# GpSimd's passes in the two row attentions of a graph-and-expert network handed to VectorE and ScalarE

## The chip, the cores and the metric

The kernel runs on one core of one Trainium2 chip. The metric is the device time of one execution in microseconds. VectorE, ScalarE, TensorE, GpSimd and SyncE are called DVE, ACT, PE, POOL and SP in the rows; PEld is TensorE's weight load.

## What is computed

A network of eight layers over 4096 nodes with 128 features: four graph layers, each followed by an expert layer, every one preceded by a layernorm and added to its input. The change concerns the second and the third graph layer, which are dense attentions over a 4096 x 4096 adjacency matrix:

```
# second graph layer ("leaky", tiles l1a_*)
Wh = x @ W;  e = leaky_relu((Wh @ a[:128])[:, None] + (Wh @ a[128:])[None, :], 0.2)
e = where((adj > 0) | eye, e, -9e15);  out = softmax(e, axis=1) @ Wh
# third graph layer ("scaled", tiles l2a_*)
logits = where(adj != 0, adj * (x @ H_v)[None, :], min)
e = where(adj != 0, exp(logits - max), 0);  out = (e / (sum(e) or 1)) @ x
```

## The kernel before

Both attentions run in `row_attention_stage` (L894), 32 tiles t of 128 rows, each tile 128 x 4096 in fp32. A holds four tiles of the adjacency matrix, L two tiles of logits, PT one tile of transposed weights in eight pieces of 512 columns. `row` (a copy in every partition of the part of the logit that depends on the column) lies in the tile x_normedT; for the leaky kind it is written by line L1207 in `second_graph_layer`. R holds the values and a column of ones, so that a product with R gives the sum of weights too.

The order of the work is written out by hand, one program for each engine, tied by counting semaphores; every engine takes its own instructions strictly in the order of the program, in a loop over groups of four tiles (q = 0 to 3).

SP (L943) loads tile t+4 into A once tile t's place is given back (`a_used`).

The leaky kind. VectorE for tile t: `stage_a(t+1)`, `stage_c(t)`, `stage_o(t-2)`. stage_a puts the diagonal in (L957), turns the tile into 0 or -1e30 (L959, one pass), adds `row` with a running maximum (L961, one pass, CUSTOM_DVE_ANT_0 in the rows), and makes the row constants c1, c2, c3 (L964 to L973); the last one counts `masked`. ScalarE's `stage_b` (L1071) then writes 0.2 A + c2 to L (4096 columns), and `raise_half` (L1082) relu(0.8 A + c3) to the second half of A. stage_c (L996) takes the maximum of A + c1 and L for the first half of the columns, GpSimd (L1051) adds A to L for the second half; when both are done PE may begin the tile. stage_o (L1004, L1013) divides by the sum and adds to x.

The scaled kind. VectorE for tile t: `stage_o(t-2)`, `make_mask(t+2)` (L990, one pass, 0 or -1e30 as bf16), `stage_a(t+1)`. GpSimd (L1057) multiplies the tile by `row` once its mask is made; stage_a (L980) waits for that product and for a free L, and adds the mask with a running maximum. ScalarE's `stage_b` (L1076) is the exponential in four pieces.

Both kinds. TensorE transposes four 128 x 128 blocks of L into one of four PSUM banks (L1128), eight such steps a tile; ScalarE copies each bank of 512 columns to PT (L1095, Exp for the leaky kind); TensorE multiplies four blocks of PT with R (L1142, two MATMUL records for each), two steps behind the transposes (LAG), and runs the lag out at the end of each group of four tiles. `l_free` gives an L back when its last block is transposed, after a wait of TensorE for its own work; `out_full` does the same for the finished product.

Of the kernel before, what the change touches and what calls it, by code (L numbers as in the profile page):

```python
# [893 lines left out]
def row_attention_stage(core, kind, adj, row, own, R, tag):  # L894

# [3 lines left out]
    AB, LB, NB, LAG, BANKS = 4, 2, T // GT, 2, 4  # L911
    HALF = N // 2
    with ExitStack() as mine:
# [3 lines left out]
        top, c1, c2, c3 = (sb(name, [P, AB]) for name in ("top", "c1", "c2", "c3"))  # L917
        den = sb("den", [P, 2])
        if not leaky:
            mask = mine.enter_context(nc.sbuf_tensor(tag + "_mask", [P, 2, N], BF16))  # L920
        landed = [core.sem(f"{tag}landed{i}") for i in range(AB)]
        a_used = [core.sem(f"{tag}a_used{i}") for i in range(AB)]
        mask_made = core.sem(tag + "mask_made")
        rows_scaled = core.sem(tag + "rows_scaled")
        masked = core.sem(tag + "masked")
        b_done = core.sem(tag + "b_done")
        raised = core.sem(tag + "raised")
        pool_used = core.sem(tag + "pool_used")
# [8 lines left out]
        with nc.Block() as block:  # L937
            @block.sync
            def _(sp):
                with sp.Fori(0, T // AB) as it:  # L940
                    for q in range(AB):
                        sp.wait_ge(a_used[q], it * 2 + 2)
                        sp.dma_start(A[:, q:q + 1, :], src[:, ds(it * AB + q, 1), :]).then_inc(landed[q], 16)  # L943

            @block.vector
            def _(dve):
                for q in range(AB):
                    dve.sem_inc(a_used[q], 2)
                dve.sem_inc(out_read, 2)

                def stage_a(it, q):
                    t, l = it * AB + q, q % LB
                    a = A[:, q, :]
                    if leaky:
                        dve.wait_ge(landed[q], it * 16 + 16)
                        diag = A[:, q:q + 1, ds(t * P, P)]
                        nc.vector.tensor_tensor(diag, diag, core.ident[:, :].unsqueeze(1), ALU.max)  # L957
                        dve.drain()
                        nc.vector.tensor_scalar(a, a, 0.0, -BIG, ALU.is_le, ALU.mult)  # L959
                        dve.drain()  # L960
                        nc.vector.tensor_tensor_reduce(a, a, row[:, :], 1.0, -3.0 * BIG, ALU.add, ALU.max,  # L961
# [9 lines left out]
                        nc.vector.tensor_scalar(c3[:, q:q + 1], own[:, ds(t, 1)], 0.8, None, ALU.mult)  # L971
                        dve.drain()
                        nc.vector.tensor_tensor(c1[:, q:q + 1], own[:, ds(t, 1)], c1[:, q:q + 1],  # L973
                                                ALU.subtract).then_inc(masked, 1)
                    else:
                        dve.wait_ge(rows_scaled, t + 1)
                        dve.wait_ge(l_free, t + 1)
                        nc.vector.memset(top[:, q:q + 1], 0.0)
                        dve.drain()
                        nc.vector.tensor_tensor_reduce(L[:, l, :], a, mask[:, q % 2, :], 1.0, -3.0 * BIG, ALU.add,  # L980
                                                       ALU.max, top[:, q:q + 1])
                        dve.drain()
                        nc.vector.tensor_scalar(c1[:, q:q + 1], top[:, q:q + 1], -0.1 * BIG, -1.0, ALU.max,
                                                ALU.mult).then_inc(masked, 1)
                        dve.sem_inc(a_used[q], 2)

                def make_mask(it, q):

# [1055 lines left out]
```

## Time and profile before

| | |
|---|---|
| time, median of 3 runs | 6275.61 us (6275.13 to 6277.38) |
| profiled execution, span from first to last instruction | 6285.4 us (its own time is not given apart from the span) |
| busy, share of the span | PE 79%, DVE 70%, PEld 54%, ACT 39%, POOL 35% |
| granted TensorE clock, mean | 0.871 |
| bytes moved by DMA | 286.53 MB |

The leaky attention lies between about 816 us (first load issued) and 1333 us of the span, the scaled one between about 4737 and 5317 us. Shares over the whole span say little of either; the rows below are read stage by stage. A busy time of PE is that of pipelined records with modelled ends. A pair such as "x8" in a row of the timeline is a merged run of instructions, the number in brackets is the idle time of the engine before it and what ended it.

### The profile page before, as it was taken

To read this page: it belongs to the slowest core of one execution; us is meant where nothing else is said; L and a number is where in the kernel's file an instruction comes from. 1 tells how busy PE (TensorE), PEld (TensorE's weight loads), DVE (VectorE), ACT (ScalarE), POOL (GpSimd) and SP (SyncE) were. 2 spreads that over 40 slices of the span, in tenths; PEclk is the share of its full clock that TensorE was granted. 3 is DMA by queue.
4 is the path that set the end of the run, shared out by engine and by line. 5 is a ranking of instruction groups with operands and counts; after the bars stand their busy time and mean duration, and the time that the engine had idled before them with its cause. 6 is when DMAs were issued, how large, how long until landed. Compare 5 with 4: busy or idle time off the path is not lost. (4 is left out here: it accounts for less than half of the span.)

```text
span 6285.4 us, 90476 instructions
## 1 busy us (share of the span) xinstructions
PE 4984.9 (79%) x28912; PEld 3372.7 (54%) x28912; DVE 4423.3 (70%) x6465; ACT 2437.2 (39%) x3267; POOL 2224.9 (35%) x1196
## 2 busy tenths in 40 slices
PE   6797868778888778887888877888835776878899
PEld 2596657754444444443444443444524676578576
DVE  8605679978787688786888868888658987621544
ACT  1003456653444434443444444444414454400322
POOL 0000023324666336664366652666504553000100
PEclk9898989977899779898789987899857988889899
DMA  0380033300000000000000000000003331066000
GB/s 20 130 293 21 0 144 136 133 17 1 1 1 1 1 1 1 1 1 1 1 1 1 1 1 1 1 1 1 1 0 134 120 124 59 0 228 227 1 0 13
DMA packets 36141, 286.53 MB, mean 46 GB/s; under 512 B 5989, under 2 KB 16797, under 8 KB 19197
## 3 DMA queue, kind: packets, MB, share of 16 engines
q1 hardware_dynamic: 35837, 282.82, 12.4%
q8 instruction: 149, 2.44, 0.2%
q14 instruction: 155, 1.27, 0.1%
HBM read 280.71 MB, written 2.10 MB: 45 GB/s over the span
## 5 line engine op out<-in xcount | busy, mean ns | idle before, releaser
L1710 POOL TENSOR_TENSOR l1f_Plow<-l1f_PT 128x1024 f16<-128x1024 f32 (+4 forms) x1096 | 1712.6, 1585 | 1491.5 <-ACT l1f_PT L1689 1489.6
L1785 DVE TENSOR_REDUCE l1f_pm<-banks 128x1 f32<-128x512 f32 (+3 forms) x2304 | 1389.4, 640 | 438.4 <-PE banks L1566 326.8
L1689 ACT ACTIVATE l1f_PT<-banks 128x1024 f32<-128x1024 f32 (+4 forms) x1408 | 1113.6, 810 | 1079.1 <-PE banks L1593 832.8
L1566 PE MATMUL banks<-l1f_kT,l1f_qT 96*128 96x512 f16 (+3 forms) x2304 | 902.9, 400 | 385.5 <-DVE l1f_pm L1785 371.5
L1611 PE MATMUL banks<-l1f_PT,l1f_V 128*97 128x512 bf16 (+3 forms) x2304 | 909.4, 397 | 17.0 <-ACT l1f_oT L1673 17.0
L1611 PE MATMUL banks<-l1f_Plow,l1f_V 128*97 128x512 f16 (+3 forms) x2304 | 876.2, 386 | 0.0
L1593 PE MATMUL banks<-l1f_qT,l1f_kT 99*128 99x512 f16 (+3 forms) x2304 | 723.2, 390 | 0.0
L1566 PEld LDWEIGHTS banks<-l1f_kT,l1f_qT 96*128 96x128 f16 x2304 | 249.9, 109 | 718.4 <-DVE l1f_pm L1785 519.7
L1710 DVE TENSOR_TENSOR l1f_Plow<-l1f_PT 128x1024 f16<-128x1024 f32 (+4 forms) x312 | 493.8, 1599 | 33.8 <-ACT l1f_PT L1689 28.4
L1611 PEld LDWEIGHTS banks<-l1f_PT,l1f_V 128*97 128x97 bf16 x2304 | 305.4, 133 | 262.4 <-issue 71.7
L1611 PEld LDWEIGHTS banks<-l1f_Plow,l1f_V 128*97 128x97 bf16 x2304 | 309.0, 134 | 210.5 <-issue 53.7
L1142 PE MATMUL banks<-l2g_R,l2a_PT 128*128 128x129 f32 x2048 | 303.5, 296 | 115.6 <-ACT l2a_PT L1095 109.5
L980 DVE CUSTOM_DVE_ANT_0 l2a_L<-l2a_A,l2a_mask 128x4096 f32<-128x4096 f32 x32 | 385.3, 12041 | 4.6 <-issue 1.6
L1057 POOL TENSOR_TENSOR l2a_A<-l2a_A,x_normedT 128x4096 f32<-128x4096 f32 x32 | 283.8, 8869 | 268.1 <-DVEq L991 268.1
L1142 PEld LDWEIGHTS banks<-l2g_R,l2a_PT 128*128 128x128 f32 x2048 | 272.6, 207 | 135.3 <-ACT l2a_PT L1095 128.9
L1593 PEld LDWEIGHTS banks<-l1f_qT,l1f_kT 99*128 99x128 f16 x2304 | 222.6, 103 | 189.8 <-issue 40.2
L1051 POOL TENSOR_TENSOR l1a_L<-l1a_A,l1a_L 128x2048 f32<-128x2048 f32 x32 | 176.0, 5501 | 364.2 <-ACT l1a_A L1082 364.2
L1142 PE MATMUL banks<-l1g_R,l1a_PT 128*128 128x129 f32 x2048 | 290.6, 289 | 12.2 <-PE banks L1128 9.3
L1142 PEld LDWEIGHTS banks<-l1g_R,l1a_PT 128*128 128x128 f32 x2048 | 266.3, 203 | 21.2 <-issue 16.7
L167 ACT ACTIVATE x_normedT<-x_normed 128x2048 f32<-128x2048 f32 x16 | 30.6, 1910 | 627.8 <-DVE x_normed L137 627.8
L1681 ACT ACTIVATE l1f_qT<-banks 3x512 f16<-3x512 f32 x128 | 75.5, 590 | 486.5 <-PE banks L1577 486.5
L1128 PE MATMUL banks<-ident,l1a_L 128*128 128x128 f32 x1024 | 165.8, 290 | 113.7 <-DVE l1a_L L996 77.5
(403 smaller groups left out, 7990.1 us busy)
## 6 DMA issues: line engine op xcount, KB each, us to landing
l0a_at<-adjT_dram SPq DMA_DIRECT2D x32, 2048.0 KB, 9.8
l1a_A<-adj_dram SPq DMA_DIRECT2D x32, 2048.0 KB, 7.9
l2a_A<-adj_dram SPq DMA_DIRECT2D x32, 2048.0 KB, 8.0
l3a_at<-adjT_dram SPq DMA_DIRECT2D x32, 2048.0 KB, 8.0
l3f_w<-L_ffn_w_dram SPq DMA_DIRECT2D x2, 1364.0 KB
out_dram<-x_nat SPq DMA_DIRECT2D x1, 2048.0 KB, 8.7
l2f_w<-L_ffn_expert_w_dram SPq DMA_DIRECT2D x3, 384.0 KB, 5.1
l0f_w<-L_ffn_W_dram SPq DMA_DIRECT2D x1, 1024.0 KB, 5.5
```

The lines of the kernel that those rows point to most:

```text
L980: nc.vector.tensor_tensor_reduce(L[:, l, :], a, mask[:, q % 2, :], 1.0, -3.0 * BIG, ALU.add, ALU.max, top[:, q:q + 1])
L1051: nc.gpsimd.tensor_tensor(half, A[:, q, HALF:N], half, ALU.add).then_inc(pool_used, 1)
L1057: nc.gpsimd.tensor_tensor(A[:, q, :], A[:, q, :], row[:, :], ALU.mult).then_inc(rows_scaled, 1)
L1128: last = nc.tensor.transpose(core.psum[b % BANKS][:, r * P:(r + 1) * P], L[:, q % LB, j * P:(j + 1) * P], core.ident[:, :])
L1142: last = nc.tensor.matmul(core.psum[6 + q % 2][:, 0:D + 1], PT[:, b, r * P:(r + 1) * P], R[:, j, :], start=(j == 0), stop=(j == T - 1))
L1566: last = nc.tensor.matmul(bank[:, 0:width], h.qT[0:STACK, e, (sg * GT + r) * P:(sg * GT + r + 1) * P], h.kT[0:STACK, c * GW:c * GW + width ...
L1593: last = nc.tensor.matmul(bank[:, lo:GW], h.kT[:, j * P:(j + 1) * P], h.qT[:, e, sg * GW + lo:(sg + 1) * GW], start=True, stop=not diag)
L1611: last = nc.tensor.matmul(core.psum[7][0:VW, lo:GW], h.V[:, j, :], part[:, k % SLOTS, jj, lo:GW], start=(j == 0 and part is h.Phigh), stop ...
L1681: nc.scalar.activation(h.qT[STACK:STACK + 3, e, sg * GW:(sg + 1) * GW], ring_bank(x)[STACK:STACK + 3, :], ACT.Copy).then_inc(s["mt_read"], 1)
L1689: last = nc.scalar.activation(h.PT[:, k % SLOTS, jj, lo:GW], core.banks[:, b + jj.start:b + jj.stop, lo:GW], ACT.Exp, scale=ROOT)
L1710: last = eng.tensor_tensor(h.Plow[:, k % SLOTS, jj, lo:GW], h.PT[:, k % SLOTS, jj, lo:GW], h.Phigh[:, k % SLOTS, jj, lo:GW], ALU.subtract)
L1785: nc.vector.tensor_reduce(h.pm[:, r, c:c + 1], ring_bank(x)[:, 0:width], AX.X, ALU.max).then_inc(s["m_read"], 1)
```

## The change

GpSimd does nothing in either attention any more.

Leaky kind: A becomes a flag, 1 for an absent edge and 0 else. ScalarE makes it for the second half of the columns (`find_absent`, relu(1 - 3.4e38 A)), two tiles ahead, between its second and third copy out of PSUM; VectorE waits for that (`absent`) at the head of stage_a and makes the first half. The diagonal is multiplied by `off` = 1 - identity. `row` is written as 2^-64 of itself (L1207), and the pass of L961 becomes (row - A) * 2^64 with the running maximum. c3 and `raise_half` go; stage_c does both halves of the columns on VectorE, each of which counts `l_ready`.

Scaled kind: mask, product with `row` and sum with maximum are three passes of VectorE in stage_a, one tile ahead; one mask tile instead of two; stage_o moves behind stage_a; the exponential goes in two halves of 2048 columns, each of which counts `l_ready`.

Both: transposes, copies and products go by pairs of banks: eight blocks a step, four steps a tile, one copy of 1024 columns out of two banks (`take_turned`), LAG 1; TensorE may begin a tile when its first half of L is ready.

```diff
+TINY = 2.0 ** -64
+HUGE = 3.4e38
...
-    AB, LB, NB, LAG, BANKS = 4, 2, T // GT, 2, 4
+    AB, LB, NB, NP, LAG = 4, 2, T // GT, T // GT // 2, 1
...
-                        sp.wait_ge(a_used[q], it * 2 + 2)
+                        sp.wait_ge(a_used[q], it + 1)
...
                 def stage_a(it, q):
                     t, l = it * AB + q, q % LB
                     a = A[:, q, :]
+                    dve.wait_ge(landed[q], it * 16 + 16)
                     if leaky:
-                        dve.wait_ge(landed[q], it * 16 + 16)
+                        dve.wait_ge(absent, t + 1)
+                        nc.vector.tensor_scalar(A[:, q, 0:HALF], A[:, q, 0:HALF], 0.0, None, ALU.is_le)
+                        dve.drain()
                         diag = A[:, q:q + 1, ds(t * P, P)]
-                        nc.vector.tensor_tensor(diag, diag, core.ident[:, :].unsqueeze(1), ALU.max)
+                        nc.vector.tensor_tensor(diag, diag, off[:, :].unsqueeze(1), ALU.mult)
                         dve.drain()
-                        nc.vector.tensor_scalar(a, a, 0.0, -BIG, ALU.is_le, ALU.mult)
-                        dve.drain()
-                        nc.vector.tensor_tensor_reduce(a, a, row[:, :], 1.0, -3.0 * BIG, ALU.add, ALU.max,
+                        nc.vector.tensor_tensor_reduce(a, row[:, :], a, 1.0 / TINY, -3.0 * BIG, ALU.subtract, ALU.max,
                                                        top[:, q:q + 1])
...
-                        nc.vector.tensor_scalar(c3[:, q:q + 1], own[:, ds(t, 1)], 0.8, None, ALU.mult)
-                        dve.drain()
...
                     else:
-                        dve.wait_ge(rows_scaled, t + 1)
+                        nc.vector.tensor_scalar(mask[:, :], a, 0.0, -BIG, ALU.is_equal, ALU.mult)
+                        dve.drain()
                         dve.wait_ge(l_free, t + 1)
-                        nc.vector.memset(top[:, q:q + 1], 0.0)
+                        nc.vector.tensor_tensor(a, a, row[:, :], ALU.mult)
                         dve.drain()
-                        nc.vector.tensor_tensor_reduce(L[:, l, :], a, mask[:, q % 2, :], 1.0, -3.0 * BIG, ALU.add,
+                        nc.vector.tensor_tensor_reduce(L[:, l, :], a, mask[:, :], 1.0, -3.0 * BIG, ALU.add,
                                                        ALU.max, top[:, q:q + 1])
-                        dve.drain()
+                        dve.drain().then_inc(a_used[q], 1)
...
                 def stage_c(it, q):
                     t, l = it * AB + q, q % LB
                     dve.wait_ge(b_done, t + 1)
-                    nc.vector.scalar_tensor_tensor(L[:, l, 0:HALF], A[:, q, 0:HALF], c1[:, q:q + 1], L[:, l, 0:HALF],
-                                                   ALU.add, ALU.max).then_inc(l_ready, 1)
+                    for h in range(2):
+                        cols = slice(h * HALF, (h + 1) * HALF)
+                        last = nc.vector.scalar_tensor_tensor(L[:, l, cols], A[:, q, cols], c1[:, q:q + 1], L[:, l, cols],
+                                                              ALU.add, ALU.max).then_inc(l_ready, 1)
                     dve.drain().then_inc(a_used[q], 1)
...
-            @block.gpsimd
...
             @block.scalar
             def _(act):
-                act.sem_inc(copied, BANKS)
+                act.sem_inc(copied, 2)
+
+                def find_absent(it, q):
+                    act.wait_ge(landed[q], it * 16 + 16)
+                    nc.scalar.activation(A[:, q, HALF:N], A[:, q, HALF:N], ACT.Relu, scale=-HUGE,
+                                         bias=1.0).then_inc(absent, 1)
...
+                        part = L[:, l, piece * HALF:(piece + 1) * HALF]
+                        nc.scalar.activation(part, part, ACT.Exp, bias=c1[:, q:q + 1]).then_inc(l_ready, 1)
+
+                def take_turned(it, q, b):
+                    n = (it * AB + q) * NP + b
+                    act.wait_ge(turned, n + 1)
+                    act.wait_ge(used, n + 1)
+                    nc.scalar.activation(PT[:, 2 * b:2 * b + 2, :], core.banks[:, 2 * (b % 2):2 * (b % 2) + 2, :],
+                                         ACT.Exp if leaky else ACT.Copy).then_inc(copied, 1)
...
+                        if leaky:
+                            if ahead:
+                                stage_b(*coming, 0)
+                            take_turned(it, q, 0)
+                            take_turned(it, q, 1)
+                            if not (last and q >= AB - 2):
+                                find_absent(*after)
+                            take_turned(it, q, 2)
+                            take_turned(it, q, 3)
+                        else:
+                            take_turned(it, q, 0)
+                            take_turned(it, q, 1)
+                            if ahead:
+                                stage_b(*coming, 0)
+                            take_turned(it, q, 2)
+                            if ahead:
+                                stage_b(*coming, 1)
+                            take_turned(it, q, 3)
...
+                    steps = [(q, b) for q in range(AB) for b in range(NP)]
...
-                            if b == 0:
-                                pe.wait_ge(l_ready if leaky else b_done, t + 1)
-                                if leaky:
-                                    pe.wait_ge(pool_used, t + 1)
-                            pe.wait_ge(copied, t * NB + (b + 1))
-                            for r in range(GT):
+                            if b % 2 == 0:
+                                pe.wait_ge(l_ready, t * 2 + (b // 2 + 1))
+                            pe.wait_ge(copied, t * NP + (b + 1))
+                            for r in range(2 * GT):
...
-                            pe.wait_ge(copied, t * NB + (b + 1 + BANKS))
-                            for r in range(GT):
-                                j = b * GT + r
+                            pe.wait_ge(copied, t * NP + (b + 3))
+                            for r in range(2 * GT):
+                                j = b * 2 * GT + r
...
-                                             ACT.Copy).then_inc(dst_in, 1)
+                                             ACT.Copy, scale=TINY).then_inc(dst_in, 1)
```

## Rows read from the trace of the kernel before

**Rows 1.** Busy us by windows: leaky, scaled attention; columns stretch, length, engines, clock.

```profile
816.00:1336.00 520.00, 391.75 (x3072) 371.95 (x3072) 444.89 (x384) 328.44 (x327) 176.03 (x32) 0.89 0.35 129
4737.00:5325.00 588.00, 406.07 (x3072) 378.86 (x3072) 502.97 (x291) 275.14 (x385) 283.80 (x32) 0.88 0.31 115
```

**Rows 2.** Timeline, DVE, start of the leaky attention (start us, length us).

```profile
824.00 0.29 DVE L957 TENSOR_TENSOR l1a_A<-l1a_A,ident 128x128 f32<-128x128 f32 x1 [8.91 <-DMA l1a_A<-adj_dram]
824.38 2.29 DVE L959 TENSOR_SCALAR l1a_A<-l1a_A 128x4096 f32<-128x4096 f32 x1
```

**Rows 3.** Tile l1a_c: duration ns min/median/max, first and last start us.

```profile
L973 DVE TENSOR_TENSOR l1a_c<-l1g_own,l1a_c x32: 158/160/4526, 832.1 to 1299.2; 128x1 f32<-128x1 f32 x32
...
L996 DVE SCALAR_TENSOR_TENSOR l1a_L<-l1a_A,l1a_c,l1a_L x32: 2336/2346/6668, 844.4 to 1307.0; 128x2048 f32<-128x2048 f32 x32
```

**Rows 4.** Tile l2a_A, the same columns.

```profile
L1057 POOL TENSOR_TENSOR l2a_A<-l2a_A,x_normedT x32: 8803/8872/8887, 4747.9 to 5271.4; 128x4096 f32<-128x4096 f32 x32
L980 DVE CUSTOM_DVE_ANT_0 l2a_L<-l2a_A,l2a_mask x32: 4426/12460/12870, 4759.2 to 5288.5; 128x4096 f32<-128x4096 f32 x32
```

**Rows 5.** Timeline, end of the scaled attention, POOL and DVE.

```profile
5254.49 8.87 POOL L1057 TENSOR_TENSOR l2a_A<-l2a_A,x_normedT 128x4096 f32<-128x4096 f32 x1 [8.21 <-DVEq L991]
...
5254.78 12.87 DVE L980 CUSTOM_DVE_ANT_0 l2a_L<-l2a_A,l2a_mask 128x4096 f32<-128x4096 f32 x1
...
5267.73 0.15 DVE L983 TENSOR_SCALAR l2a_c<-l2a_top 128x1 f32<-128x1 f32 x1
...
5269.01 2.29 DVE L990 TENSOR_SCALAR l2a_mask<-l2a_A 128x4096 bf16<-128x4096 f32 x1
...
5288.53 4.43 DVE L980 CUSTOM_DVE_ANT_0 l2a_L<-l2a_A,l2a_mask 128x4096 f32<-128x4096 f32 x1
```

**Rows 6.** Tile l2a_c, the same columns.

```profile
L983 DVE TENSOR_SCALAR l2a_c<-l2a_top x32: 153/153/155, 4772.1 to 5293.0; 128x1 f32<-128x1 f32 x32
```

**Rows 7.** Groups by line and form, DVE: busy us, mean ns.

```profile
L1933 DVE TENSOR_TENSOR x_normed<-x_normed,l1w_ng 128x4096 f32<-128x4096 f32 x1 | 4.4, 4425 | 0.1
```

**Rows 8.** Timeline, DVE: last row of leaky; first and last of scaled.

```profile
1332.90 0.35 DVE L1013 SCALAR_TENSOR_TENSOR x_nat<-banks,l1a_den,x_nat 128x128 f32<-128x128 f32 x1
...
4745.46 2.30 DVE L990 TENSOR_SCALAR l2a_mask<-l2a_A 128x4096 bf16<-128x4096 f32 x1 [14.15 <-DMA l2a_A<-adj_dram]
...
5316.92 0.35 DVE L1013 SCALAR_TENSOR_TENSOR x_nat<-banks,l2a_den,x_nat 128x128 f32<-128x128 f32 x1
```

**Rows 9.** Timeline, PE in the leaky attention.

```profile
1000.82 1.06 PE L1142 MATMUL banks<-l1g_R,l1a_PT 128*128 128x129 f32 x8
1002.16 0.65 PE L1128 MATMUL banks<-ident,l1a_L 128*128 128x128 f32 x4 [0.28 <-PE banks L1142]
1002.64 1.06 PE L1142 MATMUL banks<-l1g_R,l1a_PT 128*128 128x129 f32 x8
1003.54 0.60 PE L1128 MATMUL banks<-ident,l1a_L 128*128 128x128 f32 x4
```

**Rows 10.** Timeline, PE in the leaky attention, after an idle stretch.

```profile
1107.11 1.11 PE L1128 MATMUL banks<-ident,l1a_L 128*128 128x128 f32 x4 [5.39 <-DVE l1a_L L996]
1108.01 1.93 PE L1142 MATMUL banks<-l1g_R,l1a_PT 128*128 128x129 f32 x8
1109.73 0.90 PE L1128 MATMUL banks<-ident,l1a_L 128*128 128x128 f32 x4
```

**Rows 11.** Busy us by windows, for the two stretches of rows 9 and 10.

```profile
1000.00:1005.00 5.00, 4.72 (x43) 4.53 (x43) 4.89 (x2) 2.30 (x5) 0.00 (x0) 1.00 0.97 351
1107.00:1110.00 3.00, 2.89 (x14) 2.90 (x15) 2.41 (x4) 1.94 (x2) 0.00 (x0) 0.50 0.63 164
```

**Rows 12.** Groups by line and form, ACT: busy us, mean ns.

```profile
L1689 ACT ACTIVATE l1f_PT<-banks 128x1024 f32<-128x1024 f32 x896 | 917.7, 1024 | 835.4 <-PE banks L1593 832.8
...
L1071 ACT ACTIVATE l1a_L<-l1a_A,l1a_c 128x4096 f32<-128x4096 f32 x32 | 118.6, 3706 | 47.6 <-DVE l1a_c L973 47.5
...
L1082 ACT ACTIVATE l1a_A<-l1a_A,l1a_c 128x2048 f32<-128x2048 f32 x32 | 63.9, 1998 | 0.0
```

More of the change, by code:

```diff
@@ L1019, in tiles @@
                         t = it * AB + q
-                        out = not (first and q < 2)
-                        if out and not leaky:
-                            stage_o(t - 2, q % 2)
-                        if not leaky and not (last and q >= AB - 2):
-                            make_mask(it if q < AB - 2 else it + 1, (q + 2) % AB)
                         if not (last and q == AB - 1):
@@ L1028, in tiles @@
                             stage_c(it, q)
-                            if out:
-                                stage_o(t - 2, q % 2)
-                if not leaky:
-                    make_mask(0, 0)
-                    make_mask(0, 1)
+                        if not (first and q < 2):
+                            stage_o(t - 2, q % 2)
                 stage_a(0, 0)
@@ L1087, in tiles @@
                         coming = (it if q < AB - 1 else it + 1, (q + 1) % AB)
+                        after = (it if q < AB - 2 else it + 1, (q + 2) % AB)
                         ahead = not (last and q == AB - 1)
-                        if leaky and ahead:
-                            stage_b(*coming)
-                        for b in range(NB):
-                            n = (it * AB + q) * NB + b
-                            act.wait_ge(turned, n + 1)
-                            act.wait_ge(used, n + 1)
-                            nc.scalar.activation(PT[:, b, :], core.psum[b % BANKS][:, :],
-                                                 ACT.Exp if leaky else ACT.Copy).then_inc(copied, 1)
-                            if leaky and ahead and b == NB // 2 - 1:
-                                raise_half(*coming)
-                            piece = b - (NB - 1 - PIECES)
-                            if not leaky and ahead and 0 <= piece < PIECES:
-                                stage_b(*coming, piece)
-                for piece in range(PIECES):
-                    stage_b(0, 0, piece)
-                if leaky:
-                    raise_half(0, 0)
+                        if leaky:
+                            if ahead:
[6 more added lines that the diff above has]
+                            take_turned(it, q, 3)
+                        else:
+                            take_turned(it, q, 0)
[6 more added lines that the diff above has]
+                            take_turned(it, q, 3)
+                if leaky:
+                    find_absent(0, 0)
+                    find_absent(0, 1)
+                    stage_b(0, 0, 0)
+                else:
+                    stage_b(0, 0, 0)
+                    stage_b(0, 0, 1)
                 with act.Fori(0, T // AB - 1) as it:
@@ L1113, in _ @@
                 pe.sem_inc(l_free, LB)
-                pe.sem_inc(used, NB)
+                pe.sem_inc(used, NP)
                 with pe.Fori(0, T // AB) as it:
-                    steps = [(q, b) for q in range(AB) for b in range(NB)]
+                    steps = [(q, b) for q in range(AB) for b in range(NP)]
                     for s in range(len(steps) + LAG):
```

65 lines of the change are left out of this document (18 added, 47 removed).

## The prediction

> **What bounds the kernel now.** The rows are read in this order: first the busy time by windows, to see which engine fills each attention, then the rows of single tiles, to see what one pass costs alone and beside GpSimd, then the timeline of TensorE, to see what its clock costs. In both attentions VectorE is the busiest engine, 445 of 520 us and 503 of 588 us, and GpSimd works 176 and 284 us beside it [rows 1]. But much of VectorE's busy time is no work of its own. The pass with the mask takes 4.43 us at its shortest and 12.46 in the median, and GpSimd's product takes 8.87 [rows 4]. The timeline shows why: the pass that starts 0.29 us after GpSimd's product takes 12.87, and the last one, which has no GpSimd beside it, 4.43 [rows 5]. VectorE stands still for as long as GpSimd works. In the leaky kind the same shows in smaller instructions: one of 128 x 1, 0.16 us in the median, took 4.53 once, and the half pass of stage_c 2.35 or 6.67 [rows 3].
>
> The tile period is read from the instruction that ends the row constants, which I call C(t): from C(0) to C(31) the leaky kind goes from 832.26 to 1299.4, 15.07 us a tile [rows 3]; the scaled kind from 4772.25 to 5293.2, 16.81 us a tile [rows 6]. After C(31) the leaky kind needs 33.9 us to its last row, the scaled kind 24.1 [rows 3, 6, 8].
>
> **Scaled kind, step by step.** GpSimd's product goes; VectorE gets it as a pass of 4096 fp32 columns of two tensors, 4.43 us by such a pass elsewhere in the kernel [rows 7]. Beside it one tile costs VectorE: mask 2.29, sum with maximum 4.43 [rows 5], three drains and gaps of 0.1, and 1.28 from the row constant to the next mask, which holds stage_o [rows 5]. Sum 2.4 + 4.55 + 4.5 + 1.3 = 12.75 us. The memset that goes is under 0.1.
>
> Can the others follow? ScalarE has four copies of 1.02, two exponentials of 2.0 [rows 12]: 8.1. TensorE at full clock starts transposes, then products, 0.44 and 0.90 apart [rows 9], so eight banks cost 10.7, and two waits for its own end 0.45 each (the step of 1.34 in place of 0.90): 11.6. The order leaves it a gap: the third group of products waits for a copy that stands behind the exponential, 3.1 us after C, and from there to the last transposes of the next tile (with the wait for the copy behind the second exponential) it needs 11.5, so the L is given back 1.9 us after the following C, and VectorE asks for it at 3.7 (stage_o and mask first). The cover is 1.8 us; if TensorE loses more than that to its clock, the product of VectorE waits. I bound that at 0.75 us a tile from above, 13.5, and at zero from below, and take 12.75, since here TensorE idles little over 1 us at a stretch.
>
> The first load lands at 4745.46 [rows 8]. C(0) is then 4757.1 (2.4 + 4.55 + 4.5 + 0.15), three tiles without stage_o 11.6 each, 28 of 12.75: C(31) = 5148.9, against 5293.2: -144. The end shrinks a little, as TensorE runs fewer, longer steps: about 20 against 24. **Scaled: -148 us; -127 with 13.5.** The tile's place in A is given back after the sum, as before, so each load still has over two tile periods to land, and nothing else stands in SP's or GpSimd's queue here.
>
> **Leaky kind, step by step.** VectorE's own work: stage_a was 8.24 us from the diagonal to C [rows 2, 3]; half of the first pass goes (2.29 to about 1.2) and c3 (0.08 off the chain): 7.1. stage_c twice 2.35 [rows 3], stage_o and drains 1.2. Together 13.0, below 15.07. So VectorE would be faster. But it gets a wait at the head of stage_a, and that is what ends last.
>
> stage_a(t+2) waits for `absent` of tile t+2, which ScalarE makes behind its second copy of tile t. That copy waits for TensorE's second group of transposes, which in TensorE's order stands behind the last products of tile t-1, and these behind the first transposes of tile t, which wait for stage_c(t), which VectorE does right after C(t+1). So every C hangs on the C before it:
>
> - stage_c, first half, 2.35 and 0.1 to TensorE: 2.45 [rows 3].
> - eight transposes, sixteen product records, the wait for their end, eight transposes: at full clock 0.92 + 2.24 + 1.07 = 4.2 [rows 9].
> - copy of 1024 columns 1.06, find_absent 2.0 (the half relu of before) [rows 12].
> - stage_a 7.1.
>
> Sum 16.8 us at full clock. VectorE idles some 4 us in it, ScalarE's other work (3.7 for stage_b [rows 12]) lies beside stage_c and the transposes. find_absent also waits for the load of tile t+2, whose place stage_c(t-2) gave back two periods earlier, so that the load is in. Behind find_absent stand the third and fourth copy on ScalarE, 2.0 us later than they could be; TensorE's third group of products waits for them, and that is off the chain.
>
> The clock makes it more. TensorE would have nothing to do from the last products it may issue to the next half of stage_c, about 5 us a tile. After an idle stretch of 5.39 us it came back at 1.2 GHz: the window shows a granted clock of 0.50, four transposes take 0.90 and eight records 1.72, and the level rises 2.9 us after the start, in the second group of transposes [rows 10, 11]; six such stretches of 4.7 to 5.5 us in this stage, all at the lower level. By these rows the second term is 1.76 for the transposes, 1.14 at the low and 1.2 at the full level for the products, 0.44, 1.07: 5.6 in place of 4.2. Sum 18.2. If the level stays low to the end of the segment it is 1.76 + 3.44 + 0.44 + 2.0 = 7.65, sum 20.3. I take 18.2, by the row with the idle stretch nearest to this one.
>
> In 7 of the 30 steps the last products of the tile before are issued ahead of the first transposes, because the lag is run out at the end of each group of four; these take 16.0 (14.8 at full clock, 16.3 low).
>
> C(0): the load lands at 824.0 [rows 2], find_absent 2.0, stage_a 7.1: 833.1; C(1) 840.2; then 23 x 18.2 + 7 x 16.0 = 531: C(31) = 1371, against 1299.4: +71.5. The end shrinks from 33.9 to about 30.5, as stage_c(31) no longer waits for GpSimd. **Leaky: +68 us; +29 at full clock, +118 at low.**
>
> A rule of the Trainium skill speaks against the second half of stage_c on VectorE. The row first: scalar_tensor_tensor over 2048 fp32 columns with two SBUF tensors takes 2.35, and a pass over twice the columns with two tensors 4.43, so it is no slower for each column [rows 3, 7]. The page "Vector Engine (DVE) Microarchitecture Reference", section "Points that are easy to get wrong", says that this instruction with two SBUF sources that are not bf16 has half the throughput. The trace disagrees; by that page of the skill the first term of the chain would grow by 2.3 us a tile and the whole change come to about -10 us, which I give 1 in 100.
>
> The scale on L1207 and ScalarE's table load at the head of its loop cost nothing: the one is an operand of an instruction that stays, the other falls into ScalarE's wait for C.
>
> **Sum.** -148 + 68 = -80. The median is 6275.6 and the span of the profiled execution 6285.4, 9.8 more; differences of spans are taken as differences of medians: 6196.
>
> **Rivals.**
> 1. The leaky wait does not bind, VectorE sets the period at 13.0. For it: VectorE is the busiest engine now [rows 1]. Against: the order of the program. Then leaky is -72, sum -220, 6055. 5 in 100.
> 2. Slower: TensorE's clock stays low through most of its work in the leaky kind. Its tile then costs 2 x 10.7 + 0.9 = 22.3, C(31) comes at 840.2 + 30 x 22.3 = 1509, leaky is +206, the sum +58: 6334. It decides from a mean leaky period of 20.3 us on, where the loss of 30 tiles eats the 148. For it: the longer the idle stretch, the surer the low level. Against: the level rose 2.9 us into the work [rows 10, 11]. 7 in 100.
> 3. TensorE swings between its levels in the scaled kind too. If it lost 2.5 us a tile there (5 us at the low level), its 11.6 would be 14.5 with 0.4 of new waits for ScalarE, and the scaled kind gain 28 x 1.75 = 49 less; sum -31, 6245. For it: waits for copies between every two groups. Against: the rows at the low level follow longer stretches [rows 10]. The Trainium skill, page "TensorE: Matmul & The Clock Gate", section "A second HAM failure mode: psum-queue depth-cycling", tells of such a swing from short idles between groups that cycle through banks; no row here shows it after idles of 1 us. 7 in 100.
> 4. The change doesn't do what it says, VectorE stays slow without GpSimd, because its long passes come from TensorE's and ScalarE's reads. The pass of 4.43 had both beside it [rows 5]. With 12.46 the scaled tile costs 20.8, +124, with leaky's +68 about 6465. 2 in 100.
>
> **How the numbers follow.** The forecast has 78 in 100; its own ends are -148 + 29 = -119 and -127 + 118 = -9. The low end of the range is 6155. At the high end I leave out the pairing of both bad ends and stop at 6245, which takes in rival 3. A measurement can tell 0.2%, about 12.6 us, from no change. Slower by more holds rival 2 and 4, 9 in 100; within it is where both bad ends meet and the page's rule holds, 5 in 100; faster the rest, 86.
>
> **What would show it.** Right: no POOL row in either attention; the scaled sum with maximum 4.43 in every row, its period 12.7 to 13.5; in the leaky kind a wait of VectorE for ScalarE's find_absent of some 4 us in 31 tiles, period 16 to 19, TensorE at 0.50 after its idle stretch. Wrong: a leaky period near 13 with no such wait, a scaled period over 14, or passes longer than 4.5 us.

## The result, and the profile after

The changed kernel takes 6332.82 us in the median of 4 runs (6326.88 to 6339.15), the kernel before 6275.37: a ratio of 1.0089, 95% interval 1.0075 to 1.0103. It is slower by 57.5 us where the forecast was faster by 80. Its profiled execution has a span of 6325.0 us, 39.6 more than that of before.

The stages are read as before: first the busy time by windows. Columns: stretch, length, then PE, PEld, DVE, ACT, POOL busy with their instructions, granted clock, DMA share, GB/s. This is the leaky and the scaled attention of the changed kernel, each from its first load to its last row:

```profile
810.80:1391.70 580.90, 411.07 (x3072) 391.40 (x3072) 369.56 (x385) 313.00 (x199) 0.00 (x0) 0.87 0.32 116
4766.20:5357.90 591.70, 425.39 (x3072) 405.20 (x3072) 385.84 (x288) 253.44 (x193) 0.00 (x0) 0.86 0.31 114
```

GpSimd is gone and VectorE is busy for 75 and 112 us less (with [rows 1]: 444.9 - 369.6, 498 - 386, since in the kernel before the scaled stretch from first load to last row holds 498 us of VectorE). Yet leaky grew from 517.2 us (816.0 to 1333.25) to 580.9, and scaled from 579.9 (4737.34 to 5317.27) to 591.7. VectorE, which filled 86% of each, now idles for over a third of both stages, and no other engine fills them.

Next the single tiles: duration ns min/median/max, first and last start. L965 and L976 are the instructions that end the row constants, C(t), in the place of L973 and L983 [rows 3, 6]; L971 is the product that GpSimd had, L973 the sum with maximum, the L980 of [rows 4].

```profile
L965 DVE TENSOR_TENSOR l1a_c<-l1g_own,l1a_c x32: 151/152/154, 827.5 to 1360.5; 128x1 f32<-128x1 f32 x32
...
L984 DVE SCALAR_TENSOR_TENSOR l1a_L<-l1a_A,l1a_c,l1a_L x64: 2342/2345/2351, 834.4 to 1368.3; 128x2048 f32<-128x2048 f32 x64
...
L976 DVE TENSOR_SCALAR l2a_c<-l2a_top x32: 152/154/154, 4786.0 to 5332.4; 128x1 f32<-128x1 f32 x32
...
L968 DVE TENSOR_SCALAR l2a_mask<-l2a_A x32: 2282/2294/2296, 4774.5 to 5314.7; 128x4096 bf16<-128x4096 f32 x32
L971 DVE TENSOR_TENSOR l2a_A<-l2a_A,x_normedT x32: 4424/4426/4426, 4776.9 to 5323.3; 128x4096 f32<-128x4096 f32 x32
L973 DVE CUSTOM_DVE_ANT_0 l2a_L<-l2a_A,l2a_mask x32: 4424/4424/4426, 4781.4 to 5327.9; 128x4096 f32<-128x4096 f32 x32
```

Every pass now has one duration: 4.42 us where the same pass took 12.46 in the median [rows 4]. So the passes did become as short as said. The period did not: 533.0 us from C(0) to C(31) in the leaky kind, 17.2 a tile instead of 15.07, and 546.4 in the scaled kind, 17.6 instead of 16.81. The rest went into waits. The view of waits, limited to each stage (who waited, for whom, us in total, times, longest):

```profile
DVE l2a_A L971 <- PEq L1106: 153.4, 29, 6.4
...
PE banks L1115 <- DVE x_nat L1001: 118.3, 29, 4.2
...
DVE l1a_A L950 <- ACT l1a_A L1029: 163.0, 31, 9.5
...
PE banks L1101 <- DVE l1a_L L984: 148.7, 31, 27.3
```

Both stages show engines that wait for one another in turn. In the scaled kind VectorE's product waits for TensorE (`l_free`, L1106), and TensorE's first products of a tile (L1115) wait for VectorE's last row of stage_o (L1001), 29 times each. In the leaky kind VectorE's half pass (L950) waits for find_absent (L1029), and TensorE's transposes (L1101) for stage_c (L984). The waits of the leaky kind were forecast; those of the scaled kind were not.

One scaled tile in the timeline of the changed kernel (start us, length, engine, line; in brackets the idle time before and its releaser):

```profile
5078.07 0.35 DVE L1001 SCALAR_TENSOR_TENSOR x_nat<-banks,l2a_den,x_nat 128x128 f32 x1 [0.18 <-issue]
...
5078.55 3.60 PE L1115 MATMUL banks<-l2g_R,l2a_PT 128*128 128x129 f32 x16 [3.74 <-DVE x_nat L1001]
5081.99 1.04 PE L1101 MATMUL banks<-ident,l2a_L 128*128 128x128 f32 x8
...
5082.87 1.95 PE L1115 MATMUL banks<-l2g_R,l2a_PT 128*128 128x129 f32 x16
...
5084.65 1.04 PE L1101 MATMUL banks<-ident,l2a_L 128*128 128x128 f32 x8
5085.82 4.42 DVE L971 TENSOR_TENSOR l2a_A<-l2a_A,x_normedT 128x4096 f32<-128x4096 f32 x1 [5.01 <-PEq L1106]
...
5090.36 4.42 DVE L973 CUSTOM_DVE_ANT_0 l2a_L<-l2a_A,l2a_mask 128x4096 f32<-128x4096 f32 x1
...
5095.76 0.35 DVE L1001 SCALAR_TENSOR_TENSOR x_nat<-banks,l2a_den,x_nat 128x128 f32 x1 [0.17 <-issue]
...
5096.25 2.08 PE L1115 MATMUL banks<-l2g_R,l2a_PT 128*128 128x129 f32 x8 [4.18 <-DVE x_nat L1001]
```

Read from one L1001 to the next, it is a ring of 17.7 us: the last row of stage_o frees an output bank; TensorE does the waiting products, and behind them in its order stand the last two groups of transposes of the same tile, which give L back (5078.42 to 5085.8: 7.4); VectorE's product and sum, 4.54 and 4.55; C, and stage_o behind it, 1.2. TensorE idles 3.7 to 4.2 us in it and comes back at the lower level (16 records in 3.60 us where 1.95 is usual), which is 1.65 of the 7.4. By windows, the granted clock is 0.59 over the stretch that begins with these products and 1.00 over the next one:

```profile
5078.50:5082.50 4.00, 3.95 (x21) 3.95 (x22) 2.29 (x1) 0.85 (x1) 0.00 (x0) 0.59 0.81 319
5083.00:5088.00 5.00, 4.71 (x43) 4.48 (x42) 2.18 (x1) 3.83 (x3) 0.00 (x0) 1.00 0.18 75
```

### The profile page after: what moved, and what is told of

The parts are those of the page before. It is cut to its first block and busy times, and to the rows that moved or that the text cites. A ratio compares the mean times of both kernels' runs of the same rounds, so it can differ in the third digit from the quotient of the medians.

```text
span 6325.0 us, 89166 instructions
## 1 busy us (share of the span) xinstructions
PE 4985.5 (79%) x28912; PEld 3396.3 (54%) x28912; DVE 4227.0 (67%) x6466; ACT 2401.7 (38%) x2947; POOL 1761.8 (28%) x1132
## 5 line engine op out<-in xcount | busy, mean ns | idle before, releaser
L1584 PE MATMUL banks<-l1f_PT,l1f_V 128*97 128x512 bf16 (+3 forms) x2304 | 904.3, 395 | 17.6 <-ACT l1f_oT L1646 15.9
L1115 PE MATMUL banks<-l2g_R,l2a_PT 128*128 128x129 f32 x2048 | 302.1, 310 | 130.7 <-DVE x_nat L1001 118.3
L1115 PEld LDWEIGHTS banks<-l2g_R,l2a_PT 128*128 128x128 f32 x2048 | 284.6, 222 | 145.0 <-issue 141.3
L1115 PE MATMUL banks<-l1g_R,l1a_PT 128*128 128x129 f32 x2048 | 279.6, 295 | 14.7 <-PE banks L1101 9.4
L1101 PE MATMUL banks<-ident,l1a_L 128*128 128x128 f32 x1024 | 156.8, 305 | 155.6 <-DVE l1a_L L984 148.7
L1115 PEld LDWEIGHTS banks<-l1g_R,l1a_PT 128*128 128x128 f32 x2048 | 266.9, 210 | 23.2 <-issue 17.0
L688 PE MATMUL banks<-l_R,l0a_at 128*128 128x129 f32 x2048 | 231.9, 276 | 15.8 <-DMA l0a_at<-adjT_dram 15.8
L971 DVE TENSOR_TENSOR l2a_A<-l2a_A,x_normedT 128x4096 f32<-128x4096 f32 x32 | 141.6, 4425 | 153.7 <-PEq L1106 153.4
L688 PE MATMUL banks<-l3g_R,l3a_at 128*128 128x128 f32 x2048 | 230.5, 276 | 13.7 <-DMA l3a_at<-adjT_dram 13.7
```

The source lines that it names most:

```text
L688: last = nc.tensor.matmul(core.psum[q % 2][:, 0:width], at[:, q, j * P:(j + 1) * P], R[:, j, 0:width], start=(j == 0), stop=(j == T - 1))
L971: nc.vector.tensor_tensor(a, a, row[:, :], ALU.mult)
L1101: last = nc.tensor.transpose(bank[:, r % GT * P:(r % GT + 1) * P], L[:, q % LB, j * P:(j + 1) * P], core.ident[:, :])
L1115: last = nc.tensor.matmul(core.psum[6 + q % 2][:, 0:D + 1], PT[:, j // GT, j % GT * P:(j % GT + 1) * P], R[:, j, :], start=(j == 0), stop= ...
L1584: last = nc.tensor.matmul(core.psum[7][0:VW, lo:GW], h.V[:, j, :], part[:, k % SLOTS, jj, lo:GW], start=(j == 0 and part is h.Phigh), stop ...
```

## The experiments

Experiments 1, 2, 3 and 5 share one chip, on which the kernel before took 6277.97 us in the median (7 runs); 4, 6, 7 and 8 share another, on which it took 6279.52 (7 runs). Each ratio is to the kernel before on the same chip.

**1. stage_o back ahead of stage_a, scaled kind** (in the changed kernel; only the order on VectorE differs):

```diff
+                        out = not (first and q < 2)
+                        if out and not leaky:
+                            stage_o(t - 2, q % 2)
                         if not (last and q == AB - 1):
                             stage_a(it if q < AB - 1 else it + 1, (q + 1) % AB)
                         if leaky:
                             stage_c(it, q)
-                        if not (first and q < 2):
-                            stage_o(t - 2, q % 2)
+                            if out:
+                                stage_o(t - 2, q % 2)
```

> The changed kernel, with stage_o put ahead of stage_a again in the scaled kind. Theory (the output wait): in the changed kernel TensorE's first products of a tile wait for stage_o, which stands behind 11.5 us of passes of stage_a on VectorE, and VectorE's product waits for the L that these transposes give back; the two waits feed each other. With stage_o ahead the scaled kind falls from 17.6 us a tile to VectorE's own 12.75, C(0) to C(31) from 546 to about 395 us, the time from 6333 to about 6182, the leaky kind as it was (533 us). Rival (the clock): TensorE comes back from its idle stretches at the low level and gives L back late wherever stage_o stands; then the period stays over 16 us and the time over 6280.

Measured: 6181.03 us, ratio 0.984 (0.9823 to 0.9857). C of the scaled kind in the view of its tile, then VectorE in the timeline about the place shown above, then TensorE's waits for copies in the view of waits of this stage:

```profile
L976 DVE TENSOR_SCALAR l2a_c<-l2a_top x32: 153/154/155, 4792.1 to 5190.5; 128x1 f32<-128x1 f32 x32
```

```profile
5075.14 0.35 DVE L1001 SCALAR_TENSOR_TENSOR x_nat<-banks,l2a_den,x_nat 128x128 f32 x1 [0.17 <-issue]
5075.58 2.29 DVE L968 TENSOR_SCALAR l2a_mask<-l2a_A 128x4096 bf16<-128x4096 f32 x1
5078.02 4.43 DVE L971 TENSOR_TENSOR l2a_A<-l2a_A,x_normedT 128x4096 f32<-128x4096 f32 x1
5082.56 4.42 DVE L973 CUSTOM_DVE_ANT_0 l2a_L<-l2a_A,l2a_mask 128x4096 f32<-128x4096 f32 x1
```

```profile
PE banks L1118 <- ACT l2a_PT L1050: 36.0, 37, 3.2
```

398.4 us from C(0) to C(31), 12.85 a tile: the product starts right behind the mask, and VectorE's own work is the period. One moved call was worth 148 us between C(0) and C(31).

**2. Four output banks in the scaled kind, stage_o where the change put it.** This tells the move apart from what it makes late: if TensorE has two more banks to write to, stage_o may come as late as it does.

```diff
-                dve.sem_inc(out_read, 2)
+                dve.sem_inc(out_read, 2 if leaky else 4)
...
-                    bank, d = core.psum[6 + parity], den[:, parity:parity + 1]
+                    bank, d = core.psum[6 + parity if leaky else 4 + q], den[:, parity:parity + 1]
...
-                                last = nc.tensor.matmul(core.psum[6 + q % 2][:, 0:D + 1],
+                                last = nc.tensor.matmul(core.psum[6 + q % 2 if leaky else 4 + q][:, 0:D + 1],
```

> The changed kernel, stage_o where the change put it, but with four output banks in the scaled kind (4 to 7) in place of two, so that the first products of a tile wait for the stage_o of four tiles earlier. Theory (the output wait): the place of stage_o does not matter once the bank is free; 12.75 us a tile, the same 6182 as with stage_o ahead. Rival (the clock): period over 16 us, over 6280. A third possibility, that it is the place of stage_o on VectorE itself and not the bank that costs: this kernel stays near 6333 while the one with stage_o ahead falls.

Measured: 6178.34 us, ratio 0.9835 (0.9818 to 0.9852), and 399.6 us from C(0) to C(31). The wait for the product's L is down from 153.4 us to 2.5 in this kernel's view by lines (busy us, mean ns, idle before and its releasers):

```profile
L971 DVE TENSOR_TENSOR l2a_A<-l2a_A,x_normedT 128x4096 f32<-128x4096 f32 x32 | 141.6, 4425 | 6.7 <-PEq L1106 2.5 <-issue 1.9
```

Two edits of different kinds, one on VectorE's order and one on TensorE's room, give the same time. What cost the scaled kind is the wait for an output bank, not any work of stage_o.

**3. find_absent at the head of ScalarE's tile** (in the changed kernel, leaky kind alone):

```diff
                         if leaky:
+                            if not (last and q >= AB - 2):
+                                find_absent(*after)
                             if ahead:
                                 stage_b(*coming, 0)
                             take_turned(it, q, 0)
                             take_turned(it, q, 1)
-                            if not (last and q >= AB - 2):
-                                find_absent(*after)
```

> The changed kernel, with ScalarE's find_absent put ahead of stage_b and the first copies. Theory (the flag chain): the leaky kind's period is the chain from stage_c over TensorE and ScalarE to the flag; with the flag made in ScalarE's idle time before stage_b it falls from 17.2 us a tile to VectorE's own 12.7 to 13.1, C(0) to C(31) from 533 to 394 to 406 us, the time to about 6200; the scaled kind as it was (546 us). Rival (the clock): TensorE's tile costs more than its 11.6 us because the low level comes back in each tile; the period stops at 15 to 16 us, the time at 6265 to 6295.

Measured: 6199.72 us, ratio 0.987 (0.9854 to 0.9887). The leaky kind goes from C(0) at 827.6 to C(31) at 1234.8 in 407.2 us, 13.1 a tile. C in the view of its tile, then the wait for find_absent, 163.0 us in the changed kernel, in this kernel's view of waits:

```profile
L965 DVE TENSOR_TENSOR l1a_c<-l1g_own,l1a_c x32: 150/153/156, 827.6 to 1234.8; 128x1 f32<-128x1 f32 x32
...
DVE l1a_A L950 <- ACT l1a_A L1029: 36.5, 28, 9.5
```

**4. find_absent behind the first copy instead of the second**, a half step on the same way (the line `take_turned(it, q, 1)` moves below it). It asks whether the chain has the links that the prediction gave it, or whether TensorE's clock sets the period.

> The changed kernel with one move in the leaky kind alone: ScalarE's find_absent of the coming tile stands behind the first of its four copies instead of behind the second. Theory (the leaky period is a chain C, first transposes, copies, find_absent, half pass, and find_absent's place in ScalarE's order decides): one copy of 2.05 us and one wait for the next transposes drop out of the chain; C 2.35 + transposes at the low clock 1.96 + copy 1.02 to 1.04 + find_absent 1.90 + VectorE's half pass to last row constant 7.0 with hand-overs = 14.3 to 14.5 us a tile instead of 17.2, so C(0) to C(31) 443 to 450 us instead of 533, and the whole about 6245 us (6235 to 6255); VectorE still waits for find_absent, but about half as long as the 163 us of the changed kernel. Rival (TensorE at its low clock bounds the leaky kind): the period stays at 17 us and the time at 6333. The scaled kind stays at 546 us from C(0) to C(31) under both.

Measured: 6218.92 us, ratio 0.9898 (0.9882 to 0.9915). C(0) to C(31) is 430.2 us, 13.9 a tile, and the wait 60.1 us. The way is the theory's, and it gained 13 us more between C(0) and C(31) than it said. TensorE's waits for stage_c, without the first of 27.3 us, come to 50 us instead of 121, and its clock is higher too, 0.94 in this stage instead of 0.87; the expectation kept the transposes at the lower level. That the clock accounts for the 13 us was not tested apart.

**5. Both orders mended** (edits 1 and 3):

> The changed kernel with both moves, stage_o ahead in the scaled kind and find_absent ahead in the leaky kind. Theory (two separate waits, each in its own stage): both gains add up, about 6333 - 150 - 133 = 6050, faster than the kernel before the change. Rival (the clock): the gains stop at TensorE's periods of 14.5 to 16 us in both stages, 6140 to 6230.

Measured: 6049.73 us, ratio 0.9631 (0.9615 to 0.9647). The two gains add up: 6333 - 152 - 133 = 6048. Both stages by windows:

```profile
813.50:1268.80 455.30, 370.90 (x3072) 350.58 (x3072) 369.71 (x385) 307.37 (x199) 0.00 (x0) 0.96 0.40 148
4642.40:5080.10 437.70, 363.94 (x3072) 345.41 (x3072) 386.31 (x288) 249.05 (x193) 0.00 (x0) 0.97 0.42 153
```

VectorE's busy time is that of the changed kernel to 0.5 us; PE's is 40 and 61 us shorter for the same records, because the clock is at 0.96 and 0.97. So the waits had cost twice: by themselves, and by the lower level after them (1.65 of the 7.4 us above).

**6. find_absent three tiles ahead**, ahead of the last copy (on top of 5):

```diff
-                        after = (it if q < AB - 2 else it + 1, (q + 2) % AB)
+                        after = (it if q < AB - 3 else it + 1, (q + 3) % AB)
...
-                            if not (last and q >= AB - 2):
-                                find_absent(*after)
...
                             take_turned(it, q, 2)
+                            if not (last and q >= AB - 3):
+                                find_absent(*after)
                             take_turned(it, q, 3)
...
+                    find_absent(0, 2)
```

> e3_both with find_absent three tiles ahead instead of two, ahead of the last copy of a tile instead of at the start of the next. Theory (in e3_both VectorE still waits 24 us in the leaky kind for find_absent, since it stands behind the last copy and that copy waits for TensorE): this wait goes, the leaky C(0) to C(31) falls from 407 to 384 to 390 us, and the time from 6050 to 6026 to 6034. Rival (the pass then delays the last copy, and TensorE's transposes and so C come later by as much): no change, 6045 to 6055.

Measured: 6025.07 us, ratio 0.9591 (0.9575 to 0.9607), the fastest of all. C(0) at 827.7 to C(31) at 1216.2 takes 388.5 us, 12.5 a tile, and in this kernel's view of waits one for find_absent is left, that of the first tile:

```profile
DVE l1a_A L950 <- ACT l1a_A L1032: 9.6, 1, 9.6
```

**7. The pairs of banks undone** (on top of 5): eight steps of 512 columns, LAG 2, eight copies a tile.

```diff
-    AB, LB, NB, NP, LAG = 4, 2, T // GT, T // GT // 2, 1
+    AB, LB, NB, LAG, BANKS = 4, 2, T // GT, 2, 4
...
-                    nc.scalar.activation(PT[:, 2 * b:2 * b + 2, :], core.banks[:, 2 * (b % 2):2 * (b % 2) + 2, :],
+                        nc.scalar.activation(PT[:, b, :], core.psum[b % BANKS][:, :],
...
```

> The kernel with both orders mended (e3_both) and with the pairs of PSUM banks undone in both kinds: ScalarE takes 512 columns at a time as before the change, eight copies a tile, and TensorE runs two steps ahead instead of one. Theory (both kinds are bound by VectorE's own passes once the orders are mended, and the pairs only save ScalarE work that is hidden): within 30 us of e3_both, 6030 to 6080. Rival (without the pairs ScalarE's longer copies reach VectorE's period of 12.9 to 13.1 us a tile): ScalarE gets eight copies of about 0.6 us instead of four of 1.02, 0.7 us a tile more, and TensorE waits for each of them; the period grows by 0.7 to 2 us a tile, 6090 to 6180.

Measured: 6081.41 us, ratio 0.9682 (0.9666 to 0.9699), 32 us over kernel 5 by the ratios. It falls between the two: the time lies just past the theory's range, but the growth is of the rival's kind, 0.6 us more a tile in either kind (424.3 and 418.3 us from C(0) to C(31)), and VectorE has the waits for it (view of waits, leaky and scaled stretch):

```profile
DVE l1a_A L950 <- ACT l1a_A L1032: 53.6, 29, 9.4
...
DVE l2a_A L971 <- PEq L1109: 24.0, 30, 2.1
```

Beside kernel 5 the first grew by 17.1 us and the second came new. The pairs are worth some 30 us. Whether the copies or TensorE's shorter steps make L and the flag late was not told apart, since the edit changes both.

**8. An idle GpSimd product in the scaled kind** (on top of 5; work is added that nothing uses):

```diff
+                idle = sb("idle", [P, N])
...
+                        for q in range(AB):
+                            pool.wait_ge(masked, it * AB + (q + 1))
+                            nc.gpsimd.tensor_tensor(idle[:, :], row[:, :], row[:, :], ALU.mult)
+                            pool.drain()
```

> e3_both with work added that nothing uses and no engine waits for: in the scaled kind GpSimd multiplies the row by itself into a tile of its own, 128x4096, once in each of the 32 tiles. It tells whether GpSimd's passes by themselves slow VectorE's. Theory (while GpSimd works on SBUF, VectorE's passes with two tensors from SBUF stand still): GpSimd's product takes 8.87 us as in the kernel before, VectorE's passes that fall beside it show 4.43 plus up to 8.4 us, the period in the scaled kind goes from 12.85 to about 21 us, C(0) to C(31) from 398 to some 650, and the whole to about 6310 us (6250 to 6350). Rival (VectorE's long passes before came from something else, such as waits for the loads): all of VectorE's passes stay at 4.43 us and the time within 20 us of 6050.

Measured: 6225.42 us, ratio 0.9908 (0.9892 to 0.9925); 174 us more than kernel 5 by the ratios. The timeline of one tile, VectorE with GpSimd's product beside it, then the rows of the mask pass and of VectorE's product over all tiles:

```profile
4900.24 7.01 POOL L1034 TENSOR_TENSOR l2a_idle<-x_normedT 128x4096 f32<-128x4096 f32 x1 [11.62 <-DVE l2a_c L976]
...
4900.30 0.16 DVE L996 TENSOR_TENSOR l2a_den<-l2a_den,banks 128x1 f32<-128x1 f32 x1
...
4901.31 8.10 DVE L968 TENSOR_SCALAR l2a_mask<-l2a_A 128x4096 bf16<-128x4096 f32 x1
4909.55 4.42 DVE L971 TENSOR_TENSOR l2a_A<-l2a_A,x_normedT 128x4096 f32<-128x4096 f32 x1
```

```profile
L968 DVE TENSOR_SCALAR l2a_mask<-l2a_A x32: 2283/8042/8192, 4647.3 to 5218.3; 128x4096 bf16<-128x4096 f32 x32
...
L971 DVE TENSOR_TENSOR l2a_A<-l2a_A,x_normedT x32: 4424/4426/11078, 4649.7 to 5226.6; 128x4096 f32<-128x4096 f32 x32
```

GpSimd works from 4900.24 to 4907.25; the mask pass, 2.29 us by itself, starts at 4901.31 and ends 2.16 us after GpSimd does. So nearly all of it is done once GpSimd is through, though the two share no tile, and VectorE's program waits for nothing of GpSimd's. The pass held up here reads one tile, where the theory spoke of passes with two; VectorE's product, which reads two, took 11.08 us in the two tiles in which it met GpSimd's. The period is 12.85 + 5.75 = 18.6 us (576.9 us from C(0) to C(31)). The theory holds, and for more than the passes that it named; its size was too large, because this product, which reads one tile twice, takes 7.01 us instead of 8.87, and its first 1.1 us lie beside stage_o's small instructions.

**9. The kernel before once more**, for a remainder. The two stages together grew by 63.7 + 11.8 = 75.5 us between the two profiled executions, the span by 39.6. Most of the rest lies between the attentions, in code that the change doesn't touch.

> The kernel before, unchanged, in one more profiled execution. The first one shows 3404.1 us between the last row of the leaky attention and the first load of the scaled one, which is code that the change doesn't touch; the changed kernel and the eight variants of it show some 30 us less there. Theory (the middle differs from execution to execution, and the first profiled execution, 9.8 us above the median of its runs, was a long one): the second execution shows 3375 to 3395 us there. Rival (the middle follows from the kernel's other code, whatever the execution): 3400 to 3408 again.

Measured: 6278.95 us, span 6277.1; a single execution, beside which another of the same kernel took 6269.68. The stretch between the last row of the leaky and the first load of the scaled attention, by windows: of the kernel before, of its second execution, of the changed kernel, of kernel 5.

```profile
1333.30:4737.30 3404.00, 2704.89 (x12928) 1462.72 (x12928) 2641.83 (x4244) 1437.35 (x1996) 1718.07 (x1107) 0.84 0.00 1
```

```profile
1329.00:4729.20 3400.20, 2702.20 (x12928) 1460.33 (x12928) 2639.36 (x4245) 1437.68 (x1996) 1718.78 (x1107) 0.84 0.00 1
```

```profile
1391.70:4766.20 3374.50, 2672.83 (x12928) 1443.88 (x12928) 2634.04 (x4244) 1438.55 (x1996) 1714.79 (x1107) 0.85 0.00 1
```

```profile
1268.80:4642.40 3373.60, 2674.28 (x12928) 1444.24 (x12928) 2637.51 (x4244) 1436.58 (x1996) 1714.90 (x1107) 0.85 0.00 1
```

It is the rival's case: 26 to 30 us go with the kernel, not with the execution. The instructions are the same in number. TensorE's busy time falls by 28 to 32 us, about as much as the stretch, at a granted clock of 0.84 against 0.85; that of its weight loads falls by 16 to 19 beside it, and VectorE's by 2 to 8. Why the clock stands a little higher there was not found.

## Why the prediction was wrong

**The step that failed** is the paragraph "Can the others follow?" of the scaled kind. It worked out when L is given back, "1.9 us after the following C", from the copies and exponentials that TensorE waits for, and had a cover of 1.8 us, "since here TensorE idles little over 1 us at a stretch". It left out the wait for `out_read` ahead of a tile's first products. stage_o's move behind stage_a was named among the parts and put into VectorE's sum, but not followed to who waits for it: TensorE, and behind those products on TensorE the transposes that give L back. L comes back 8.7 us after C (5077.15 to 5085.8), TensorE idles 3.7 to 4.2 us a tile, and the wait that was put at nothing is 153.4 us. "A scaled period over 14" was named as a sign of being wrong; it was 17.6. With this wait taken away in two ways (experiments 1 and 2) the step's other terms hold: VectorE's sum of 12.75 us a tile was 12.85, -148 us for the stage was 437.7 - 579.9 = -142 (437.7 by the window of kernel 5, whose scaled kind is that of experiment 1), and the end after C(31), forecast at 20, took 20.0. The kernel as a whole would then have come to 6181; the forecast was 6196. That the two lie so near is in part chance, since the parts outside the attentions gave back some 35 us (below) that no step had.

**The leaky kind** went as forecast: +63.7 us against +68, C(0) to C(31) 533 against 538. From one C to the next, 22 ordinary tiles took 16.7 to 19.4 us, on the mean 18.4 against 18.2; the 8 in which the lag is run out took 14.4 to 16.1, on the mean 15.2 against 16.0 (the forecast counted 23 and 7). So the sum was met by two errors that offset each other. In one of the longer tiles, 18.93 us (stage_c from 1060.52 to 1079.45), the term that was short is TensorE's: 6.5 us from the first transposes to the end of the second, against 5.6, as the lower level lasted into the products:

```profile
1062.99 1.96 PE L1101 MATMUL banks<-ident,l1a_L 128*128 128x128 f32 x8 [4.58 <-DVE l1a_L L984]
...
1064.75 3.40 PE L1115 MATMUL banks<-l1g_R,l1a_PT 128*128 128x129 f32 x16
...
1070.48 1.90 ACT L1029 ACTIVATE l1a_A<-l1a_A 128x2048 f32<-128x2048 f32 x1
...
1072.41 1.23 DVE L950 TENSOR_SCALAR l1a_A<-l1a_A 128x2048 f32<-128x2048 f32 x1 [6.47 <-ACT l1a_A L1029]
```

In the next tile the products took 2.50 us and this term the forecast 5.6. VectorE's wait is 6.5 us in the tile shown, on the mean 5.3 (163.0 in 31) against "some 4". Experiments 3, 4 and 6 move find_absent alone, and the period follows it: 17.2 us a tile in the changed kernel, 13.9 in experiment 4, 13.1 in 3 and 12.5 in 6.

**The rivals.** None came, and the 9 in 100 for a slower kernel stood on two that did not. Rival 1's leaky period (13.0) is what experiment 6 brings about (12.5), by the mended order. Rival 2 did not come: 17.2 us is below its 20.3, and that its time, 6334, is almost the one measured is chance, as it put all of the loss into the leaky kind. Rival 3 had the right stage and a wrong reason: TensorE does fall to the lower level in the scaled kind, but after the idle stretches of 3.7 to 4.2 us that stage_o causes. The Trainium skill's rule beside it (page "TensorE: Matmul & The Clock Gate", section "A second HAM failure mode: psum-queue depth-cycling") is not borne out by the runs: in experiment 1 TensorE waits 37 times for a copy, 36 us in all (its line of waits above), and keeps 0.97. Rival 4 did not come: no pass takes over 4.43 us, and experiment 8 shows GpSimd alone making the mask pass long. The half throughput of scalar_tensor_tensor that the page "Vector Engine (DVE) Microarchitecture Reference" of the Trainium skill states (section "Points that are easy to get wrong") did not come either: 2.34 to 2.35 us in all 64 (L984 above), as before the change [rows 3].

**The sum.** Scaled missed by 160 us (-148 to +11.8), leaky by -4; the untouched parts gave back 30 between the attentions and 5 ahead of them, which no step had; the medians lie 18 us farther apart than the profiled executions do (57.5 against 39.6). With 1 us behind them, 160 - 4 - 35 - 1 + 18 is, but for rounding, the 137 us between 6196 and 6333.

## What to carry to other kernels

When an instruction moves in one engine's order, follow every semaphore that it counts to the engine that waits, and then what stands behind that wait: here one call moved behind 11.5 us of passes closed a ring between VectorE and TensorE and ate a gain of 150 us. Where two engines wait for each other once a tile, look for the link that can be made early or doubled (a flag three tiles ahead, two more output banks), since the ring costs its whole length whatever the busy shares say. And take work off GpSimd where VectorE works on the same memory, but count what it frees only after the new order has been walked through.

## What the runs showed of the hardware that was not expected

- Not every instruction of VectorE is held up by GpSimd: beside the same product in experiment 8, the instructions of stage_o on 128 x 1 kept their 0.15 to 0.17 us, while the pass of 4096 columns went from 2.29 to 8.04 in the median. In the kernel before, one of 128 x 1 did take 4.53 us once [rows 3]. That one reads two tiles in SBUF, those of stage_o at most one such tile beside PSUM; the mask pass reads one and is held up all the same, so what decides is open.
- A GpSimd product of one tile with itself took 7.01 us in the median, that of two tiles 8.87 [rows 4].
- The stretch of 3400 us between the attentions took 26 to 30 us less in the changed kernel and in kernel 5, at a clock higher by 0.01, with the same instructions. Its cause stays open.
